# Node stage of layer 2 taken into layer 2's edge loop of a four-layer graph network, one rank of nodes per turn

## The chip, the cores and the metric

The kernel runs on one core of a Trainium2 chip. The metric is the device time of one execution in microseconds, lower is better. The engines are named as in the profile: PE (TensorE matmul), PEld (its weight loads), DVE (VectorE), ACT (ScalarE), POOL (GpSimd), SP (SyncE, which here only issues transfers). A "q" behind a name is that engine's sequencer.

## What is computed

2048 nodes with 512 features, 32768 edges sorted by destination, float32. Four message-passing layers follow each other, each ending in a residual sum and a layer norm:

```python
x = _layernorm(x + _L0_gnn_ref(x, ...))      # weighted sum of projected neighbours
x = _layernorm(x + _L1_gnn_ref(x, ...))      # relu messages, two-layer MLP with batch norm
x = _layernorm(x + _L2_gnn_ref(x, ...))      # the layer of this change
x = _layernorm(x + _L3_gnn_ref(x, ...))      # neighbour mean, two projections, inner layer norm
```

Layer 2, cut to its core:

```python
x0, x1 = _lin_irreps(x0, x1, W_up0, W_up1)           # node projection, before the edges
tpw = h @ W_mlp4 / 8                                 # h: hidden rows of a small MLP of the edge
w1, w2, w3, w4 = jnp.split(tpw, 4, axis=-1)
s0, s1 = x0[sender], x1[sender]
p1 = w1 * s0 * y0
p2 = (w2 * s0)[:, :, None] * y1[:, None, :]
p3 = w3[:, :, None] * s1 * y0[:, None, :]
p4 = w4 * jnp.einsum('eum,em->eu', s1, y1) / SQRT3
msg0 = segment_sum(concat([p1, p4]), receiver)       # 256 columns
msg1 = segment_sum(concat([p2, p3], axis=1), receiver)   # 256 x 3 columns
o0, o1 = _lin_irreps(msg0, msg1, W_out0, W_out1)     # the node stage: 1024 -> 512 columns
out = concat([o0, o1]) / 10
```

So each node has a row of 1024 sums, which the node stage takes to 512 columns, adds to x and normalizes. Layer 3 then gathers the normalized rows of its senders from HBM, so it can't start before the last of them is stored.

## The kernel before

**Tiling.** Nodes are 16 bins of 128 (NT = 16). Edges are put in slots so that two tiles of 128 slots (a group) belong to one bin: 288 tiles, 144 groups, 18 turns of 16 tiles (U = 16, TURNS = 18). The bins stand in rank order, smallest first, so that after 9(k + 1) groups the bin of rank k has all of its edges. A small table `rank_d` gives the bin at a rank; `ranked` (L313 to L316) loads one entry of it into a register of an engine. `turns` writes the first and last turns out and puts the others in a hardware loop.

**One tile of layer 2's edge loop.** POOL gathers the senders' rows (L543) and makes a one-hot matrix of the tile's receivers (L532). ACT starts the dot product (L898) and makes four scaled copies of the one-hot (L902). PE turns the hidden rows of tile T + 2 into weights at the start of step T (L1249, L1250, into bank 4 or 5), and then multiplies the products of tile T by the scaled one-hots (L1266, L1268, L1270, banks 0 to 3). DVE forms the products of tile T + 2 in step T with five instructions (L1672, L1675, L1677, L1679, L1682), and in every second step adds the two banks of a finished group to `acc`, 16 bins of 1024 sums (L1705, two instructions).

**What ties them.** PE's L1249 in step T waits until DVE has the products of tile T (`L2_prod`, L1682). DVE's L1675 for tile T waits for the weights of tile T, which PE makes in step T - 2. DVE's accumulation in an odd step T waits until PE has finished tile T (`L2_seg`, L1270):

```python
wait(pe, sem("L2_prod"), T - 1)          # weights2, T two tiles ahead
nc.tensor.matmul(bank[4 + j % 2][:, :], slots, we_hi[:, :], start=True, stop=False)
...
dve.wait_ge(sem("L2_seg"), T + 1)        # edges2 of DVE, odd steps
v.tensor_tensor(at, at, bank[2 * part + b][:, :], ALU.add)
```

At the start of each turn DVE loads two packed words, the bins of the turn's eight groups, into registers (`bin_registers`).

**The node stage of layer 2** stands behind the loop, in bin order. PE waits for all 144 groups (L1276) and does eight 128x128 matmuls a bin (L1284, 16 instructions a bin in the trace, 256 in all) into banks 4 to 7 in turn. DVE adds the result to x (L1716, L1717), takes the moments (L1721, L1722) and makes scale and shift (L1727, L1728); ACT does the square root (L724) and writes the normalized row (L927). SP stores each bin to `table[2]` (L451). POOL clears `acc` for layer 3 when half of the bins are through PE (L557), waits for all stores and starts layer 3's gathers (L562). ACT also makes layer 3's list of senders (L923). Layer 3's own node stage already runs inside its edge loop, a rank each turn from turn 3 on (L1743, L1746 are its moments on DVE).

Of the kernel before, what the change touches and what calls it, by code (L numbers as in the profile page):

```python
# [20 lines left out]
ALU = mybir.AluOpType  # L21
# [3 lines left out]
P = 128  # L25
N = 2048
D = 512
E = 32768
NT = N // P
# [53 lines left out]

FIRST3 = 5
# [18 lines left out]
def build(nc, a):  # L103
    ctx = ExitStack()
    with ctx:
# [152 lines left out]
        dz = [wbuf[:, at:at + D] for at in (5632, 6144, 7168, 7680)]  # L258
# [8 lines left out]
        s2d.close()  # L267
        iota_b = iota[:, 0:NT]
# [53 lines left out]
        def _(sp):  # L322
# [122 lines left out]
            with sp.Fori(1, TURNS - 1) as i:  # L445
                stack2(i)
            stack2(TURNS - 1)

            for n in range(NT):
                sp.wait_ge(sem("x_norm"), 2 * NT + n + 1)  # L450
                sp.dma_start(table[2][n * P:n * P + P, :], x_res[:, n, :]).then_inc(sem("L2_st"), 16)  # L451
# [12 lines left out]
        def _(pool):  # L464
# [59 lines left out]
            pool.memset(wbuf[:, 0:768], 0.0).then_inc(sem("s_wz"), 1)  # L524
            pool.memset(acc[:, :], 0.0).then_inc(sem("s_az"), 1)
# [29 lines left out]

            pool.wait_ge(sem("L2_mm"), NT // 2)
            pool.memset(acc[:, 0:NT * D], 0.0).then_inc(sem("s_az"), 1)  # L557
# [9 lines left out]
        def _(act):  # L567
# [344 lines left out]

            def edges2(i):
                for j in range(U):
# [4 lines left out]
            turns(act, TURNS, edges2)  # L919


            act.wait_ge(sem("L2_acc"), NG)
            nc.scalar.activation(idx3[:, :], small[:, :, C_SRC], ACT.Copy).then_inc(sem("L3_idx"), 1)  # L923

            def normed2(n):
                act.wait_ge(sem("L2_sh"), n + 1)
                nc.scalar.activation(x_res[:, n, :], dz[n % 4], ACT.Identity, bias=sh0[:, n % 4:n % 4 + 1],  # L927
                                     scale=sc0[:, n % 4:n % 4 + 1]).then_inc(sem("x_norm"), 1)

            for n in range(NT):  # L930
                root(2, n, n % 4)
                if n > 0:
                    normed2(n - 1)
            normed2(NT - 1)


# [59 lines left out]
        def _(pe):  # L996
# [257 lines left out]

            def edges2(i):
                for j in range(U):
                    T = i * U + j
                    weights2(i, j + 2)
                    pe.wait_ge(sem("L2_ohy"), T * 4 + 4)
# [13 lines left out]
            turns(pe, TURNS, edges2)  # L1273


            pe.wait_ge(sem("L2_acc"), NG)  # L1276
            for n in range(NT):
                s = n % 4
                wait(pe, sem("L2_nz"), n - 3)

                for m, (k0, k1) in enumerate(((0, 7), (4, 1), (5, 2), (6, 3))):
                    for r, k in enumerate((k0, k1)):
                        at = n * 2 * D + P * k
                        ins = nc.tensor.matmul(bank[4 + s][:, P * m:P * m + P], acc[:, at:at + P], wo[:, 2 * min(m, 1) + r, :],  # L1284
                                               start=r == 0, stop=r == 1)
                ins.then_inc(sem("L2_mm"), 1)

            pe.wait_ge(sem("L2_nz"), NT)
# [71 lines left out]
        def _(dve):  # L1360
# [332 lines left out]

            def edges2(i):
                regs = bin_registers(bin_d, i)
                for j in range(U):
                    T = i * U + j
                    products2(i, j + 2)
                    if j % 2:
# [8 lines left out]
            turns(dve, TURNS, edges2)  # L1708


            def sum2(n):
                k = n % 4
                z, x = dz[k], x_res[:, n, :]
                dve.wait_ge(sem("L2_mm"), n + 1)
                wait(dve, sem("x_norm"), 2 * NT + n - 3 if n > 3 else 0)
                v.scalar_tensor_tensor(z[:, 0:P], bank[4 + k][:, 0:P], C_OUT, x[:, 0:P], ALU.mult, ALU.add)  # L1716
                v.scalar_tensor_tensor(z[:, P:D].rearrange("p (u m) -> p u m", m=3),  # L1717
                                       bank[4 + k][:, P:D].rearrange("p (m u) -> p u m", m=3), C_OUT,
                                       x[:, P:D].rearrange("p (u m) -> p u m", m=3), ALU.mult, ALU.add).then_inc(sem("L2_nz"), 1)
                dve.wait_ge(sem("L2_nz"), n + 1)  # L1720
                step(v.bn_stats(stats[:, k, :], z))  # L1721
                v.bn_aggr(mv[:, k, :], stats[:, k, :]).then_inc(sem("norm_mv"), 1)  # L1722

            def shift2(n):
                k = n % 4
                dve.wait_ge(sem("norm_std"), NORMS[2] + n + 1)
                step(v.reciprocal(sc0[:, k:k + 1], std[:, k:k + 1]))  # L1727
                v.scalar_tensor_tensor(sh0[:, k:k + 1], mv[:, k, 0:1], -1.0, sc0[:, k:k + 1], ALU.mult, ALU.mult)\  # L1728
                    .then_inc(sem("L2_sh"), 1)

            for n in range(NT):
                sum2(n)
                if n > 0:
                    shift2(n - 1)
# [4 lines left out]
            dve.wait_ge(sem("s_az"), 3)  # L1739
# [110 lines left out]
```

## Time and profile before

| | |
|---|---|
| median of 3 runs | 2631.0 us (2630.87 to 2631.59) |
| the profiled execution, its time | 2631.54 us |
| its span, first to last instruction | 2629.5 us |
| busy: PE, PEld | 2332.3 us (89%), 1463.7 us (56%) |
| busy: DVE, ACT, POOL | 2050.8 us (78%), 1249.8 us (48%), 1636.5 us (62%) |
| mean granted TensorE clock | 0.965 |

Layer 2's edge loop takes the span from some 1526 to 2177 us, its node stage to 2210 us, and layer 3 the rest. Times are microseconds from the first instruction of the span. A busy share counts only what an engine executes. In a timeline row the bracket is the time for which the engine had stood idle before the row, and what the trace takes to have ended it; that attribution is inferred. Ends of matmuls are modelled.

### The profile page before, as it was taken

Reading aid. Unit: us, or ns where it says so; the run is one execution under the profiler, and the core shown is the slowest. Engines: PE = TensorE matmul, PEld = TensorE weight load, DVE = VectorE, ACT = ScalarE, POOL = GpSimd, SP = SyncE. Lnnn points to the kernel's source line nnn. Section 1 sums busy time; section 2 is a strip of 40 time slices with the busy share of each in tenths; the row PEclk is TensorE's granted clock in tenths of the full one; section 3 lists DMA queues with packets and bytes.
Section 4 is the critical chain, followed back from the end, with each engine's and each line's share of the span. In section 5 each row is a group of like instructions: output and inputs, shape, how many; then the busy total and the mean of one; then the engine's idle time right before and its main releaser. Section 6 shows DMA issues by size and latency. Waiting matters only on the chain.

```text
span 2629.5 us, 48898 instructions
## 1 busy us (share of the span) xinstructions
PE 2332.3 (89%) x9788; PEld 1463.7 (56%) x9788; DVE 2050.8 (78%) x4996; ACT 1249.8 (48%) x3293; POOL 1636.5 (62%) x1715
## 2 busy tenths in 40 slices
PE   2877727999957999998999789999999997899998
PEld 1466613444425666654444668888888886344443
DVE  8699935888778999995643579999999996365555
ACT  1488832333244555653231567777777772011111
POOL 4877777777757766662000267777777763777774
PEclk9999968999988999999999889999999998999999
DMA  7522238888866777773000254544544543777776
GB/s 270 161 66 60 62 85 273 291 286 293 280 200 207 219 218 219 218 204 61 0 1 0 94 166 148 152 140 147 152 140 148 152 116 127 225 208 205 203 201 131
DMA packets 222803, 428.86 MB, mean 163 GB/s; under 512 B 100624, under 2 KB 102288, under 8 KB 222608
## 3 DMA queue, kind: packets, MB, share of 16 engines
q0 software_dynamic: 99072, 308.37, 41.1%
q1 hardware_dynamic: 117200, 109.56, 13.2%
q10 hardware_dynamic: 6464, 10.20, 1.2%
q8 instruction: 23, 0.38, 0.1%
q14 instruction: 44, 0.36, 0.0%
HBM read 363.65 MB, written 62.13 MB: 162 GB/s over the span
## 4 chain that ended last, share of the span: by engine, by line
PE 66%; DVE 6%; DMA 5%; issue 3%; ACT 2%; POOL 2%; DVEq 1%; ACTq 0%; SPq 0%; POOLq 0%
PE bank L1266 8%; PE bank L1088 8%; PE bank L1147 6%; PE bank L1268 6%; PE bank L1349 6%; PE bank L1179 4%; PE bank L1166 4%; DMA gath<-nodes,idx 3%; PE bank L1121 3%; PE bank L1122 2%; PE bank L1249 2%; PE bank L1250 2%; PE bank L1069 2%; PE bank L1270 2%; PE bank L1308 2%
## 5 line engine op out<-in xcount | busy, mean ns | idle before, releaser
L543 POOL DMA_INDIRECT gath<-nodes,idx x288 | 295.5, 1026 | 205.2 <-ACT idx L886 98.1
L902 ACT ACTIVATE scaled<-wbuf,slot 128x128 f32<-128x128 f32 x1152 | 364.1, 387 | 0.7 <-PE bank L1270 0.7
L501 POOL DMA_INDIRECT gath<-nodes,idx x288 | 282.4, 981 | 122.8 <-issue 68.4
L562 POOL DMA_INDIRECT gath<-nodes,idx x288 | 280.4, 974 | 121.5 <-PE bank L1349 59.0
L488 POOL DMA_INDIRECT slots_by_dst<-stage_d,drow x256 | 282.0, 1102 | 117.0 <-issue 78.5
L1266 PEld LDWEIGHTS bank<-scaled,prod 128*128 128x128 f32 x2304 | 302.6, 192 | 25.1
L501 POOL DMA_INDIRECT gath<-projected,idx x272 | 263.1, 967 | 85.0 <-issue 53.3
L1266 PE MATMUL bank<-scaled,prod 128*128 128x128 f32 x2304 | 304.4, 275 | 0.0
L1349 PE MATMUL bank<-gath,oh 128*128 128x512 f32 x576 | 285.1, 607 | 20.8 <-DMA gath<-nodes,idx 20.0
L1088 PE MATMUL bank<-gath,small 128*128 128x512 f32 x544 | 264.2, 603 | 11.5 <-issue 5.3
L1508 DVE TENSOR_TENSOR acc<-acc,bank 128x512 f32 x272 | 186.6, 686 | 106.0 <-PE bank L1088 93.7
L1268 PE MATMUL bank<-scaled,prod 128*128 128x384 f32 x576 | 234.2, 488 | 0.0
L1049 PE MATMUL bank<-of_tile,of_lane 128*128 128x272 f32 x1024 | 170.8, 310 | 60.2 <-ACT of_lane L655 60.2
L1147 PE MATMUL bank<-msg,oh 128*128 128x512 f32 x432 | 220.6, 592 | 0.5 <-ACT msg L756 0.5
L1808 DVE TENSOR_TENSOR acc<-acc,bank 128x512 f32 x144 | 98.7, 686 | 148.4 <-PE bank L1349 137.8
L1562 DVE TENSOR_TENSOR msg<-bank,gath 128x512 f32<-128x512 f32 x288 | 191.0, 681 | 29.5 <-PE bank L1122 22.1
L756 ACT ACTIVATE msg<-msg 128x512 f32<-128x512 f32 x216 | 134.2, 632 | 153.8 <-DVE msg L1562 153.8
L898 ACT ACTIVATE dot<-gath,slot 128x128 f32<-128x128 f32 x288 | 115.2, 400 | 187.3 <-DVE prod L1682 186.7
L1121 PE MATMUL bank<-we_hi,rowT 128*128 128x512 f32 x288 | 191.6, 665 | 2.7 <-DVE msg L1562 2.2
L1349 PEld LDWEIGHTS bank<-gath,oh 128*128 128x128 f32 x576 | 105.3, 193 | 158.0 <-issue 147.1
L1049 PEld LDWEIGHTS bank<-of_tile,of_lane 128*128 128x128 f32 x1024 | 142.7, 192 | 88.9 <-DVE of_lane L1452 63.2
L532 POOL TENSOR_SCALAR wbuf<-iota,slot 128x128 f32<-128x128 f32 x288 | 182.1, 632 | 9.4 <-PE bank L1270 0.5
(257 smaller groups left out, 4930.6 us busy)
## 6 DMA issues: line engine op xcount, KB each, us to landing
acc<-slots_by_dst SPq DMA_DIRECT2D x70, 320.0 KB, 4.5
last_parts<-hidden SPq DMA_DIRECT2D x36, 512.0 KB, 3.7
gath<-nodes,idx POOLq DMA_INDIRECT x864, 3.7
slots_by_dst<-pad_d SPq DMA_DIRECT2D x1, 11520.0 KB, 35.4
hidden<-last_hi SPq DMA_DIRECT2D x72, 128.0 KB
hidden<-last_lo SPq DMA_DIRECT2D x72, 128.0 KB
stage_d<-in_edge_attr SPq DMA_DIRECT2D x32, 256.0 KB
nodes<-gath SPq DMA_DIRECT2D x32, 256.0 KB, 2.0
```

The lines of the kernel that those rows point to most:

```text
L488: pool.indirect_dma_start(slots_d, bass.IndirectOffsetOnAxis(ap=drow[:, h, k:k + 1], axis=0), stage_d[:, h, k, :], None).then_inc(sem(f"s_ ...
L501: pool.indirect_dma_start(gath[k][:, :], None, source, bass.IndirectOffsetOnAxis(ap=idx[:, h, k:k + 1], axis=0))\
L543: pool.indirect_dma_start(gath[k][:, :], None, table[1], bass.IndirectOffsetOnAxis(ap=idx[:, h, k:k + 1], axis=0))\
L562: pool.indirect_dma_start(gath[T % H8][:, :], None, table[2], bass.IndirectOffsetOnAxis(ap=idx3[:, T:T + 1], axis=0)).then_inc(sem(f"gath{ ...
L902: nc.scalar.activation(scaled[j % 4][:, m, :], oh2[:, k, :], ACT.Copy, scale=y[:, m:m + 1])\
L1049: ins = nc.tensor.matmul(bank[value][:, 0:ST0], of_lane[j % 4][:, value, :], of_tile[j % 4][:, :], start=isinstance(i, int) and i == 0 and ...
L1088: nc.tensor.matmul(bank[j % 4][:, :], oh0[:, k, :], gath[k][:, :], start=True, stop=True)\
L1121: nc.tensor.matmul(bank[j % 4][:, :], rows, we_hi[:, :], start=True, stop=False)
L1147: nc.tensor.matmul(bank[4 + j // 2 % 2][:, :], oh1[:, j % H8, :].bitcast(F32), msg[j % 4][:, :], start=j % 2 == 0, stop=j % 2 == 1).then_i ...
L1266: nc.tensor.matmul(bank[b][:, P * c:P * c + P], q[:, 1 + c, :], o[:, 0, :], start=first and c == 0, stop=last and c == 3, skip_group_check ...
L1268: nc.tensor.matmul(bank[2 + b][:, 0:3 * P], q[:, 0, :], o[:, 1:4, :], start=first, stop=False, skip_group_check=True)
L1349: nc.tensor.matmul(at, oh3[:, k, :], gath[k][:, :], start=first, stop=last).then_inc(sem("L3_seg"), 1)
```

## The change

Layer 2's node stage goes into the edge loop. From turn 3 on, turn i handles rank k = i - 3, so ranks 0 to 14 are done in turns 3 to 17, and rank 15 behind the loop. Five turns instead of one are written out ahead of the hardware loop (FIRST2 = 5). In a turn:

- ACT loads the rank's bin, after step 1 copies the bin's 1024 sums to `kept` (`keep2`), and after step 4 clears them in `acc` from a tile of zeros (`clear2`). After step 12 it does the square root, after step 15 the normalized row.
- PE does two of the eight matmuls in each of the steps 5 to 8, behind the weights of tile j + 2, from `kept` into bank 6.
- DVE loads the rank's bin behind the turn's eight bins; in step 10 it does the sum and moments (`sum2`) behind the products of tile 12, and in step 14 scale and shift (`shift2`).
- SP stores the rank of turn i - 4 behind that turn's loads of hidden rows.
- POOL's clearing of `acc` behind the loop goes away; POOL fills `zeros` once before the loop.

Cut to its core (the tail after the loop on each engine does rank 15 the same way; ACT there also makes layer 3's list between `clear2` and the square root):

```diff
+FIRST2 = 5
-        dz = [wbuf[:, at:at + D] for at in (5632, 6144, 7168, 7680)]
+        z2, zeros, kept = wbuf[:, 5632:6144], wbuf[:, 6144:6656], wbuf[:, 7168:8192]
...
+            def store_rank2(k):
+                n = ranked(mybir.EngineType.SP, rank_d, k)
+                sp.wait_ge(sem("x_norm"), 2 * NT + k + 1)
+                sp.dma_start(table[2][bass.ds(n * P, P), :], x_flat[:, bass.ds(n * D, D)]).then_inc(sem("L2_st"), 16)
...
+            with sp.Fori(4, TURNS) as i:
+                stack2(i)
+                store_rank2(i - 4)
+            store_rank2(NT - 2)
+            store_rank2(NT - 1)
...
+            pool.memset(zeros, 0.0).then_inc(sem("s_wz"), 1)
...
-            pool.wait_ge(sem("L2_mm"), NT // 2)
-            pool.memset(acc[:, 0:NT * D], 0.0).then_inc(sem("s_az"), 1)
...
+            def keep2(k, n):
+
+                act.wait_ge(sem("L2_acc"), NG // NT * (k + 1))
+                wait(act, sem("L2_mm"), k)
+                nc.scalar.activation(kept, acc[:, bass.ds(n * (2 * D), 2 * D)], ACT.Copy).then_inc(sem("L2_kept"), 1)
+
+            def clear2(k, n):
+                act.wait_ge(sem("L2_kept"), k + 1)
+                gate(act)
+                at = acc[:, bass.ds(n * (2 * D), 2 * D)].rearrange("p (h d) -> p h d", h=2)
+                nc.scalar.activation(at, expand(zeros, 1, 2), ACT.Copy).then_inc(sem("L2_clear"), 1)
...
                     scaled2(i, j + 3)
+                    if j == 1 and started:
+                        keep2(k, n)
+                    if j == 4 and started:
+                        clear2(k, n)
+                    if j == 12 and started:
+                        root(2, k, 0)
+                    if j == 15 and started:
+                        normed2(k, n)
...
+            def nodes2(k, m):
+
+                if m == 0:
+                    pe.wait_ge(sem("L2_kept"), k + 1)
+                    wait(pe, sem("L2_z"), k)
+                for r, at in enumerate(((0, 7), (4, 1), (5, 2), (6, 3))[m]):
+                    ins = nc.tensor.matmul(bank[6][:, P * m:P * m + P], kept[:, P * at:P * at + P], wo[:, 2 * min(m, 1) + r, :],
+                                           start=r == 0, stop=r == 1)
+                if m == 3:
+                    ins.then_inc(sem("L2_mm"), 1)
...
                     weights2(i, j + 2)
+                    if 5 <= j < 9 and (not isinstance(i, int) or i >= 3):
+                        nodes2(i - 3, j - 5)
...
+            def sum2(k, n):
+                dve.wait_ge(sem("L2_mm"), k + 1)
+                wait(dve, sem("x_norm"), 2 * NT + k)
+                x = x_flat[:, bass.ds(n * D, D)]
+                v.scalar_tensor_tensor(z2[:, 0:P], bank[6][:, 0:P], C_OUT, x[:, 0:P], ALU.mult, ALU.add)
...
+                dve.wait_ge(sem("L2_z"), k + 1)
+                v.bn_stats(stats[:, 0, :], z2).then_inc(sem("L2_bs"), 1)
+                dve.wait_ge(sem("L2_bs"), k + 1)
+                gate(dve)
+                v.bn_aggr(mv[:, 0, :], stats[:, 0, :]).then_inc(sem("norm_mv"), 1)
...
                 regs = bin_registers(bin_d, i)
+                started = not isinstance(i, int) or i >= 3
+                if started:
+                    n = ranked(mybir.EngineType.DVE, rank_d, i - 3)
                 for j in range(U):
                     T = i * U + j
                     products2(i, j + 2)
+                    if j == 10 and started:
+                        sum2(i - 3, n)
+                    if j == 14 and started:
+                        shift2(i - 3)
...
-            dve.wait_ge(sem("s_az"), 3)
+            dve.wait_ge(sem("L2_clear"), NT)
```

## Rows read from the trace of the kernel before

**Rows 1.** Windows view, 100 us inside layer 2's loop: busy by engine, PEclk, DMA share, GB/s.

```profile
1800.00:1900.00 100.00, 100.00 (x626) 84.04 (x626) 98.40 (x267) 70.89 (x236) 73.88 (x89) 1.00 0.48 142
```

**Rows 2.** Timeline round a turn boundary of layer 2's loop: start us, length us, engine, line.

```profile
1853.22 0.48 PE L1249 MATMUL bank<-we_hi,last_parts 128*128 128x512 f32 x1
...
1855.45 0.48 PE L1249 MATMUL bank<-we_hi,last_parts 128*128 128x512 f32 x1
...
1855.91 0.47 DVE L1672 SCALAR_TENSOR_TENSOR dot<-gath,slot,dot 128x128 f32<-128x128 f32 x1 [0.52 <-PE bank L1270]
...
1857.47 0.27 DVE L1682 SCALAR_TENSOR_TENSOR prod<-dot,bank 128x128 f32<-128x128 f32 x1
...
1857.80 0.50 PE L1249 MATMUL bank<-we_hi,last_parts 128*128 128x512 f32 x1
...
1860.05 0.48 PE L1249 MATMUL bank<-we_hi,last_parts 128*128 128x512 f32 x1
...
1862.06 0.27 DVE L1682 SCALAR_TENSOR_TENSOR prod<-dot,bank 128x128 f32<-128x128 f32 x1
...
1862.38 0.50 PE L1249 MATMUL bank<-we_hi,last_parts 128*128 128x512 f32 x1
...
1891.81 0.46 DVE L1672 SCALAR_TENSOR_TENSOR dot<-gath,slot,dot 128x128 f32<-128x128 f32 x1 [0.54 <-PE bank L1270]
```

**Rows 3.** Timeline, first and last product instruction of that turn's tile 9, and PE's step 9.

```profile
1870.79 0.34 DVE L1672 SCALAR_TENSOR_TENSOR dot<-gath,slot,dot 128x128 f32<-128x128 f32 x1
...
1872.11 0.27 DVE L1682 SCALAR_TENSOR_TENSOR prod<-dot,bank 128x128 f32<-128x128 f32 x1
...
1873.53 0.48 PE L1249 MATMUL bank<-we_hi,last_parts 128*128 128x512 f32 x1
```

**Rows 4.** Timeline near the end of layer 2's loop, an accumulation that waits.

```profile
2167.00 0.38 PE L1270 MATMUL bank<-wbuf,prod 128*128 128x128 f32 x2
...
2167.14 0.48 PE L1249 MATMUL bank<-we_hi,last_parts 128*128 128x512 f32 x1
...
2167.68 1.28 DVE L1705 TENSOR_TENSOR acc<-acc,bank 128x512 f32 x2 [0.21 <-issue]
```

**Rows 5.** Timeline of the node stage, from the last accumulation on.

```profile
2175.66 1.28 DVE L1705 TENSOR_TENSOR acc<-acc,bank 128x512 f32 x2 [2.24 <-PE bank L1270]
...
2177.00 28.85 PE L1284 MATMUL bank<-wbuf,acc 128*128 128x128 f32 x256 [1.64 <-DVE acc L1705]
...
2179.09 0.29 DVE L1716 SCALAR_TENSOR_TENSOR wbuf<-bank,x_res 128x128 f32<-128x128 f32 x1 [2.14 <-PE bank L1284]
...
2180.82 0.29 ACT L724 ACTIVATE std<-mv,eps_ln 128x1 f32<-128x1 f32 x1 [1.85 <-DVE mv L1722]
...
2180.87 0.29 DVE L1716 SCALAR_TENSOR_TENSOR wbuf<-bank,x_res 128x128 f32<-128x128 f32 x1
...
2182.73 0.29 DVE L1716 SCALAR_TENSOR_TENSOR wbuf<-bank,x_res 128x128 f32<-128x128 f32 x1
...
2208.64 0.29 ACT L724 ACTIVATE std<-mv,eps_ln 128x1 f32<-128x1 f32 x1 [0.80 <-DVE mv L1722]
...
2208.88 1.52 ACT L927 ACTIVATE x_res<-wbuf,sh,sc 128x512 f32<-128x512 f32 x2
...
2213.19 1.02 POOL L562 DMA_INDIRECT gath<-nodes,idx  x1 [14.65 <-DMA nodes<-x_res]
```

**Rows 6.** Timeline of DVE in layer 3's loop, from L1743.

```profile
2432.09 0.69 DVE L1743 BATCH_NORM_STATS2 st<-acc 128x6 f32<-128x512 f32 x1
...
2432.93 0.18 DVE L1746 BATCH_NORM_AGGREGATE mv<-st 128x2 f32<-128x6 f32 x1
...
2433.39 0.69 DVE L1808 TENSOR_TENSOR acc<-acc,bank 128x512 f32 x1 [0.28 <-issue]
```

**Rows 7.** Line L315 (a rank's bin into a register), DVE's sequencer.

```profile
L315 DVEq TENSOR_LOAD <-rank_d x16: 303/310/324, 2280.1 to 2616.1; - x16
```

**Rows 8.** Waits of ACT in layer 2's loop, 1600 to 2150 us.

```profile
ACT dot L898 <- DVE prod L1682: 160.2, 153, 1.7
```

More of the change, by code:

```diff
@@ L444, in _ @@
             load(beta3, a["beta"], "s_dense")
-            with sp.Fori(1, TURNS - 1) as i:
-                stack2(i)
[L447 to L451, printed above, removed]
+            def store_rank2(k):
+                n = ranked(mybir.EngineType.SP, rank_d, k)
+                sp.wait_ge(sem("x_norm"), 2 * NT + k + 1)
+                sp.dma_start(table[2][bass.ds(n * P, P), :], x_flat[:, bass.ds(n * D, D)]).then_inc(sem("L2_st"), 16)
+            for i in range(1, 4):
+                stack2(i)
+            with sp.Fori(4, TURNS) as i:
[3 more added lines that the diff above has]
+            store_rank2(NT - 1)
             sp.wait_ge(sem("L3_seg"), U)
@@ L911, in _, with normed2 @@
                 scaled2(0, T)
+            def keep2(k, n):
[7 more added lines that the diff above has]
+                nc.scalar.activation(at, expand(zeros, 1, 2), ACT.Copy).then_inc(sem("L2_clear"), 1)
+            def normed2(k, n):
+                act.wait_ge(sem("L2_sh"), k + 1)
+                nc.scalar.activation(x_flat[:, bass.ds(n * D, D)], z2, ACT.Identity, bias=sh0[:, 0:1], scale=sc0[:, 0:1])\
+                    .then_inc(sem("x_norm"), 1)
             def edges2(i):
+                k = i - 3
+                started = not isinstance(i, int) or i >= 3
+                if started:
+                    n = ranked(mybir.EngineType.Activation, rank_d, k)
                 for j in range(U):
@@ L917, in edges2 @@
                     scaled2(i, j + 3)
-            turns(act, TURNS, edges2)
-            act.wait_ge(sem("L2_acc"), NG)
-            nc.scalar.activation(idx3[:, :], small[:, :, C_SRC], ACT.Copy).then_inc(sem("L3_idx"), 1)
[L925 to L934, printed above, removed]
+                    if j == 1 and started:
[6 more added lines that the diff above has]
+                        normed2(k, n)
+            act.wait_ge(sem("s_wz"), 2)
+            turns(act, TURNS, edges2, first=FIRST2)
+            n = ranked(mybir.EngineType.Activation, rank_d, NT - 1)
+            keep2(NT - 1, n)
+            clear2(NT - 1, n)
+            nc.scalar.activation(idx3[:, :], small[:, :, C_SRC], ACT.Copy).then_inc(sem("L3_idx"), 1)
+            root(2, NT - 1, 0)
+            normed2(NT - 1, n)
             def root3(k, second):
@@ L1271, in edges2 @@
                                      skip_group_check=True).then_inc(sem("L2_seg"), 1)
-            turns(pe, TURNS, edges2)
+            turns(pe, TURNS, edges2, first=FIRST2)
+            for m in range(4):
+                nodes2(NT - 1, m)
             pe.wait_ge(sem("L2_acc"), NG)
[L1277 to L1288, printed above, removed]
+            pe.wait_ge(sem("L2_z"), NT)
             def own_turn3(k):
@@ L1706, in edges2 @@
                         ins.then_inc(sem("L2_acc"), 1)
[L1708 to L1734, printed above, removed]
+            turns(dve, TURNS, edges2, first=FIRST2)
+            n = ranked(mybir.EngineType.DVE, rank_d, NT - 1)
+            sum2(NT - 1, n)
             shift2(NT - 1)
             dve.wait_ge(sem("x_norm"), 3 * NT)
-            dve.wait_ge(sem("s_az"), 3)
+            dve.wait_ge(sem("L2_clear"), NT)
             dve.wait_ge(sem("s_dense"), 16 * 6)
```

11 lines of the change are left out of this document (added).

## The prediction, made before the change was built or run

> **What bounds the kernel now.** I read the windows view of layer 2's loop first. In 100 us PE is busy for all 100.00, DVE for 98.40, ACT for 70.89 [rows 1]. Taken by themselves these shares say PE, with DVE close behind. So I read next, in the timeline, what each step of PE waits for. PE's L1249 opens a step; without a wait two of them are 2.23 us apart (1853.22 to 1855.45), and 16 such steps would be 35.7 us. Behind a turn boundary they are longer: 1855.45, 1857.80, 1860.05, 1862.38 are 2.35, 2.25 and 2.33 us apart [rows 2]. In both long ones DVE's L1682 ends just ahead: 1857.47 + 0.27 = 1857.74 against 1857.80, and 1862.06 + 0.27 = 1862.33 against 1862.38 [rows 2]. That is the semaphore by which PE waits for the products of its own tile. The modelled ends of the matmuls cover these stalls, so the busy share doesn't show them. They come in every turn: DVE's first product of a turn starts at 1855.91 and again at 1891.81, a turn of 35.90 us, 0.2 more than 16 free steps of PE [rows 2]. **DVE sets the pace**, by a hair. It stands idle only at the boundary, 0.52 to 0.54 us [rows 2]; the trace names PE as the cause, but at that moment DVE's sequencer is loading the turn's bins into registers, so I count it as DVE's own work. There is no slack on DVE in which something could be hidden.
>
> How far ahead DVE may get matters too. Call lead the time from the end of a tile's products to PE's step of that tile. It is near zero for tiles 2 and 4 of a turn [rows 2] and 1873.53 - 1872.38 = 1.15 us for tile 9 [rows 3], about the most that it reaches. The upper bound is the accumulation: at 2167.68 DVE starts it 0.30 us after the modelled end of the tile's last matmul (2167.38) and 0.54 us after PE's next step began (2167.14), after an idle 0.21 [rows 4]. As the accumulation of tile T stands behind the products of T + 2, the lead for an odd tile can't exceed one step less 0.54, that is 2.23 - 0.54 = 1.69 us, without DVE waiting.
>
> **What goes away.** The node stage lies bare on the path: the last accumulation ends at 2175.66 + 1.28 = 2176.94, PE's 256 matmul instructions take 28.85 us from 2177.00 on, DVE does one bin each 1.86 us (2180.87 to 2182.73), and the last normalized row is finished at 2208.88 + 1.52 = 2210.40 [rows 5]. That is 33.46 us. POOL's gathers for layer 3 start at 2213.19, released by the last store [rows 5], so what follows the last row stays as it is, only earlier. POOL's clearing of the sums is over by then and pays nothing.
>
> Rank 15 keeps a tail. Copy of 1024 sums on ACT: not in the trace; two 512-wide ones take 1.52 us together at L927 [rows 5]; below that is one of them, 0.8, and above both, 1.6; I take 1.2, as a wider instruction pays its start once. PE's eight products to DVE's first sum: 2177.00 to 2179.09, 2.1. Sum and moments to the square root: 2179.09 to 2180.82, 1.7, plus 0.1 as in layer 3's loop (below). Square root to the end of the row: 2208.64 to 2210.40, 1.8 [rows 5]. Together 6.9, with a handoff 7.0. Clearing and the list of senders run on ACT beside PE and DVE. **Saved behind the loop: 33.5 - 7.0 = 26.5 us.**
>
> **What the loop gains, per turn, for 15 turns.**
> PE: 28.85 / 16 = 1.80 us, 0.45 in each of steps 5 to 8 [rows 5]. A PE turn of its own is then 35.7 + 1.8 = 37.5.
> DVE, node work: 1.86 a bin [rows 5]. In layer 3's loop the same pair of moments goes from 2432.09 to 2432.93 (0.84) and lets the next instruction start at 2433.39, after 0.28 idle [rows 6]. In the node stage these are 0.73 and 0.10, so a bin inside a loop costs 0.11 + 0.36 more, and about 0.1 for the separate scale and shift: 2.4 together. Bounds 1.86 and 2.8.
> DVE, the rank's register: a load of 0.31 [rows 7] on a sequencer that already holds DVE up at this boundary by 0.52, with the address ahead of it and the register work behind it, which no row here shows; nearest is the 0.52 of the boundary's own load and register work [rows 2], and I take 0.55. Bounds 0 (if it ran ahead) and 0.7.
> DVE, waits for PE: new. Steps 5 to 8 grow by 1.80 us while DVE has no added work until step 10, so the lead grows by that. Tile 9: 1.15 + 4 x 0.45 = 2.95, where a step of 2.68 allows 2.68 - 0.54 = 2.14: DVE waits 0.8 in its accumulation. Tile 11: about 1.2 + 1.8 - 0.8 = 2.2, where 1.69 is allowed: 0.5 more. Then sum2 takes over 2 us at once: tile 13, even from the highest lead, would have 1.2 + 1.8 - 1.3 - 2.1, below zero, so PE stalls, the lead restarts at nothing, and scale, shift and the register load stall PE again at tiles 2 and 4. DVE loses 1.3 to PE, and PE can't use what it gained. Bounds 0 and 1.6.
> So a turn grows by 2.4 + 0.55 + 1.3, rounded 4.3, to some 40.2 us, against 37.5 for PE alone. 15 x 4.3 = 64.5.
>
> ACT adds per turn about 1.2 + 1.2 (copy, clear), 0.3 and 0.8 [rows 5], and a register load, some 4 us. It waits 160.2 us for DVE in 550 us, 10.4 a turn [rows 8]; that hides it. If that cover were gone, each late `dot` or `scaled` would be late for DVE or PE by the same. The Sqrt's table load moves from behind the loop into turn 3, under the same cover. SP's wait for the row of rank i - 4 stands ahead of the hidden rows of turn i + 1, but ACT has finished that row in turn i - 1: free. The 16 stores are the same and now spread. POOL fills a small tile of zeros ahead of the clearing that it does anyway: under 1 us, once, beside the batch-norm stage.
>
> **Sum.** 64.5 - 26.5 = +38.0 us. The profiled execution has a span of 2629.5 and a time of 2631.54, the median is 2631.0; 2631.0 + 38 = 2669.0.
>
> **Rivals.**
> A. As above: DVE sets the pace and its rhythm clashes with PE's. With the bounds of its terms a turn grows by 3.4 to 5.0: 15 x 3.4 - 26.5 = +24.5 and +48.5, 2655 to 2680. For it: [rows 2, 4]. Against: the lead's ceiling rests on one pattern near the end of the loop. Chance 0.57.
> B. DVE sets the pace, but doesn't wait for PE (its slow products move to other tiles and the lead stays low). A turn grows by 1.9 to 3.2: +2 to +21, 2633 to 2653, middle 2645. Chance 0.21.
> C. PE sets the pace, the other side. What looks like a full DVE contains stretched products: from L1672 to L1682 it is 1.56 us at tile 2 [rows 2] and 1.32 at tile 9 [rows 3]. If steps lengthened by nodes let DVE work unstretched, DVE's added 1.9 to 2.4 fit beside PE's added 1.8. Then a turn is 37.5, 1.6 more than now: 15 x 1.6 - 26.5 = -2.5, 2628.5. It decides when DVE's turn, all included, falls below 37.5, that is when its additions, net of that stretch, come to less than 1.6 us. For it: PE's 100.00 [rows 1]. Against: the two releases [rows 2]. The Trainium skill (Perfetto Trace Analysis, Identifying the Most-Contended Engine) calls matmul busy time a bad measure of how near PE is to its limit and would go by occupancy on DVE: by that rule the sum is A's or B's and not C's, and the trace agrees, with 0.2 us of hidden stall a turn while PE shows 100.00. Chance 0.14.
> D. ACT becomes late: keep and clear, 1.2 each, stand ahead of `scaled`, and no idle is left behind them. Up to 2 us a turn on top of A: 2680 to 2700. Against it: [rows 8]. Chance 0.08.
> That the change doesn't do what it says isn't a rival: the waits above leave it no other order.
>
> **The numbers.** A measurement of this kernel tells changes over 0.2%, 5.3 us. Predicted 2669.0, from A. The range 2633 to 2682 holds A, B and the edge of D, about 8 in 10. Slower by more than 0.2% (above 2636.3): A, D and most of B, 0.83. Within: the lower edge of B and most of C, 0.12. Faster: the rest of C, 0.05.
>
> **What would show it.** In the changed profile: turns of some 40 us between the first products of turns, from turn 4 on, against 35.90; an idle time of DVE ahead of L1705's counterpart in steps 7 and 11 of each turn, with PE as releaser; L1682 ending right ahead of PE's step at tiles 13 or 14, 2 and 4; DVE busy below 98% and PE no longer at 100; the last row finished some 7 us after the last accumulation. Turns of 37.4 us with no stall before L1249 would make it wrong (C); DVE without waits at L1705 would make the third term wrong (B); idle DVE behind ACT's `dot` would be D.

## The result, and the profile after

The changed kernel takes 2663.4 us (median of 4 runs, 2661.5 to 2664.4) against 2630.9 before: a ratio of 1.0129, 95% interval 1.0117 to 1.0142, 32 us slower. The profiled execution has a span of 2659.6 us and a time of 2661.5.

The windows view of the same 100 us as [rows 1] (busy us of PE, PEld, DVE, ACT, POOL, granted clock, DMA share, GB/s):

```profile
1800.00:1900.00 100.00, 96.03 (x612) 81.06 (x611) 92.01 (x255) 70.07 (x220) 67.50 (x82) 1.00 0.46 137
```

PE is at 96.03 instead of 100.00, DVE at 92.01 instead of 98.40: both have more work in the loop and both are less busy. So each waits, for the other engine or, as the next rows show, for its own sequencer.

The timeline round a turn boundary, to hold against [rows 2] (L1700, L1710, L1761, L1275 are the old L1672, L1682, L1705, L1249):

```profile
1869.62 1.28 DVE L1761 TENSOR_TENSOR acc<-acc,bank 128x512 f32 x2
...
1870.20 0.48 PE L1275 MATMUL bank<-we_hi,last_parts 128*128 128x512 f32 x1
...
1872.32 0.47 DVE L1700 SCALAR_TENSOR_TENSOR dot<-gath,slot,dot 128x128 f32<-128x128 f32 x1 [1.42 <-issue]
...
1873.77 0.27 DVE L1710 SCALAR_TENSOR_TENSOR prod<-dot,bank 128x128 f32<-128x128 f32 x1
...
1874.10 0.51 PE L1275 MATMUL bank<-we_hi,last_parts 128*128 128x512 f32 x1 [1.43 <-DVE prod L1710]
...
1912.34 0.47 DVE L1700 SCALAR_TENSOR_TENSOR dot<-gath,slot,dot 128x128 f32<-128x128 f32 x1 [1.43 <-issue]
```

A turn is 1912.34 - 1872.32 = 40.02 us where it was 35.90; the turns of the hardware loop have it within 0.03, from its second to its last but one (its first took 39.91, its last 39.56). DVE stands idle for 1.42 us at the boundary instead of 0.52, and now PE's wait can be seen: 1.43 us ahead of L1275, released by L1710. What DVE's sequencer does in that time stands in its own rows, the loads of the bins (L1509) and of the rank's bin (L316) at this boundary:

```profile
L1509 DVEq TENSOR_LOAD <-bin_d x1: 536/536/536, 1870.1 to 1870.1; - x1
...
L316 DVEq TENSOR_LOAD <-rank_d x1: 500/500/500, 1871.3 to 1871.3; - x1
```

The first starts while the accumulation still runs (1869.62 to 1870.90), the second ends at 1871.8, and behind it stand only register operations until DVE's 1872.32.

The timeline of steps 7 to 9 of that turn, to hold against [rows 3, 4], and the accumulation of step 11:

```profile
1888.15 0.28 DVE L1710 SCALAR_TENSOR_TENSOR prod<-dot,bank 128x128 f32<-128x128 f32 x1
...
1888.82 0.48 PE L1275 MATMUL bank<-we_hi,last_parts 128*128 128x512 f32 x1
...
1889.46 1.28 DVE L1761 TENSOR_TENSOR acc<-acc,bank 128x512 f32 x2 [1.03 <-PE bank L1309]
...
1891.49 0.48 PE L1275 MATMUL bank<-we_hi,last_parts 128*128 128x512 f32 x1
...
1894.29 1.28 DVE L1761 TENSOR_TENSOR acc<-acc,bank 128x512 f32 x2 [0.38 <-PE bank L1309]
...
1900.34 1.27 DVE L1761 TENSOR_TENSOR acc<-acc,bank 128x512 f32 x2
```

The products of tile 9 end at 1888.43, PE's step 9 begins at 1891.49: a lead of 3.06 us where it was 1.15. DVE has run into PE: it waits 1.03 us ahead of the accumulation of step 7 and 0.38 ahead of that of step 9, which stand behind the products of tiles 9 and 11. The accumulation of step 11, at 1900.34, has no wait. (Where the prediction's list of signs and the expectations below name steps 7 and 11, the second wait is this one of step 9.)

The same turn, DVE's node work in steps 10 and 14 and the first product instruction behind each, to hold against [rows 5, 6]:

```profile
1897.01 0.28 DVE L1726 SCALAR_TENSOR_TENSOR wbuf<-bank,x_res 128x128 f32<-128x128 f32 x1
...
1897.79 0.69 DVE L1731 BATCH_NORM_STATS2 stats<-wbuf 128x6 f32<-128x512 f32 x1
...
1898.63 0.18 DVE L1734 BATCH_NORM_AGGREGATE mv<-stats 128x2 f32<-128x6 f32 x1
...
1898.81 0.35 DVE L1700 SCALAR_TENSOR_TENSOR dot<-gath,slot,dot 128x128 f32<-128x128 f32 x1
...
1907.61 0.15 DVE L1738 RECIPROCAL sc<-std 128x1 f32<-128x1 f32 x1
...
1908.12 0.35 DVE L1700 SCALAR_TENSOR_TENSOR dot<-gath,slot,dot 128x128 f32<-128x128 f32 x1
```

From 1897.01 to 1898.81 is 1.80 us in one piece, and DVE goes on without an idle. Scale and shift take another 0.51 (1907.61 to 1908.12), so the node work occupies DVE for 2.31 us a turn.

The timeline behind the loop, to hold against [rows 5]; and the windows view of PE's part of it:

```profile
2227.12 1.28 DVE L1761 TENSOR_TENSOR acc<-acc,bank 128x512 f32 x2 [1.05 <-PE bank L1309]
...
2228.53 1.06 ACT L921 ACTIVATE wbuf<-acc 128x1024 f32 x1 [1.52 <-DVE acc L1761]
...
2229.64 3.42 PE L1287 MATMUL bank<-wbuf 128*128 128x128 f32 x16 [2.82 <-ACT wbuf L921]
...
2233.20 0.29 DVE L1726 SCALAR_TENSOR_TENSOR wbuf<-bank,x_res 128x128 f32<-128x128 f32 x1 [4.80 <-PE bank L1287]
...
2235.97 0.81 ACT L931 ACTIVATE x_res<-wbuf,sh,sc 128x512 f32 x1 [0.63 <-DVE sh L1741]
...
2239.86 1.02 POOL L566 DMA_INDIRECT gath<-nodes,idx  x1 [29.98 <-DMA nodes<-x_res]
```

```profile
2229.60:2233.10 3.50, 3.42 (x16) 3.12 (x16) 0.00 (x0) 1.63 (x2) 0.00 (x0) 0.57 0.00 0
```

The last row is finished at 2236.78, 8.38 us after the last accumulation (2228.40), where it took 33.46. The last rank's 16 matmul instructions took 3.42 us at a mean granted clock of 0.57 (most of them at the lower level, 1.2 GHz), after PE had stood idle for 2.8 us.

**Where the time went.** From PE's first product of the loop to the last accumulation: 647.65 us before (1529.29 to 2176.94), 704.57 after (1523.83 to 2228.40), +56.9. Behind the loop -25.1. What is left, -5.5 us ahead of the loop and +3.7 in layer 3, is nearly all in parts that the change doesn't touch. No run ties these two to the change: the start of the loop lies between 1523 and 1533 us in the profiles of the other runs, and layer 3 takes 419 to 424 us in them, against 419.1 before and 422.8 after. Sum +30, the difference of the spans.

### The profile page after: what moved, and what is told of

Read it like the earlier page. It is cut to its first block, busy times and chain, and to the rows that moved or that the text cites. A ratio compares the mean times of both kernels' runs of the same rounds, so it can differ in the third digit from the quotient of the medians.

```text
span 2659.6 us, 48933 instructions
## 1 busy us (share of the span) xinstructions
PE 2333.9 (88%) x9788; PEld 1466.9 (55%) x9788; DVE 2047.9 (77%) x4996; ACT 1276.8 (48%) x3325; POOL 1628.9 (61%) x1715
## 4 chain that ended last, share of the span: by engine, by line
PE 61%; DVE 10%; issue 5%; DMA 4%; ACT 2%; DVEq 2%; POOL 1%; ACTq 0%; SPq 0%; POOLq 0%
PE bank L1114 8%; PE bank L1305 6%; PE bank L1173 6%; PE bank L1377 6%; PE bank L1307 5%; PE bank L1205 4%; PE bank L1192 4%; PE bank L1147 3%; DMA gath<-nodes,idx 3%; PE bank L1148 2%; PE bank L1095 2%; PE bank L1336 2%; PE bank L1275 2%; PE bank L1343 2%; PE bank L1276 2%
## 5 line engine op out<-in xcount | busy, mean ns | idle before, releaser
L1536 DVE TENSOR_TENSOR acc<-acc,bank 128x512 f32 x272 | 186.9, 687 | 103.3 <-PE bank L1114 90.4
L1840 DVE TENSOR_TENSOR acc<-acc,bank 128x512 f32 x144 | 98.8, 686 | 153.8 <-PE bank L1377 145.2
L1761 DVE TENSOR_TENSOR acc<-acc,bank 128x512 f32 x288 | 184.0, 679 | 22.5 <-PE bank L1309 21.8
```

## The experiments

Twelve runs. Each is compared with the kernel before in the same session; its median there was 2634.1 for the first four and 2629 for the others. A "turn" is the distance between the first products of turns 9 and 10. M is the theory of the prediction's rival A, with the three terms as measured in the changed kernel: node work, register load, waits for PE.

### Is DVE the pace, and are the three terms separate?

`e2_pe_light`:

```diff
                     if 5 <= j < 9 and (not isinstance(i, int) or i >= 3):
-                        nodes2(i - 3, j - 5)
+                        if j == 8:
...
+                            nc.tensor.matmul(bank[6][:, 0:P], kept[:, 0:P], wo[:, 0, :], start=True, stop=True)\
+                                .then_inc(sem("L2_mm"), 1)
```

> Leaves out, in turns 3 to 17, seven of PE's eight matmuls of a rank (one stays in step 8, for its semaphore), so ranks 0 to 14 get a wrong sum. DVE and ACT do all of theirs. Theory M: PE's turn is 35.7 + 0.2, DVE's is 35.9 + 1.8 + 0.9 = 38.6 without waits: the lead no longer builds up, the waits in steps 7 and 11 go, and a turn is 38.5 to 38.8 us; about 1.4 x 13 = 18 us less than the changed kernel, 2645. Rival R1 (PE sets the pace): 35.9 to 36.2 a turn, 2605. Rival R2 (no coupling): 40.0 a turn.

Timeline, DVE's first products of two turns:

```profile
1869.14 0.47 DVE L1704 SCALAR_TENSOR_TENSOR dot<-gath,slot,dot 128x128 f32<-128x128 f32 x1 [1.42 <-issue]
...
1907.77 0.47 DVE L1704 SCALAR_TENSOR_TENSOR dot<-gath,slot,dot 128x128 f32<-128x128 f32 x1 [1.42 <-issue]
```

A turn of 38.63 us; 2642.5 in its one run. PE had 1.6 us less to do and the turn fell by 1.39, which is what DVE had waited in steps 7 and 9 (1.41); no row of that turn shows such a wait. DVE alone needs 38.6, above PE's 37.5. R1 and R2 fall.

`e3_dve_light`:

```diff
                 regs = bin_registers(bin_d, i)
-                if started:
-                    n = ranked(mybir.EngineType.DVE, rank_d, i - 3)
...
                     if j == 10 and started:
-                        sum2(i - 3, n)
+                        dve.wait_ge(sem("L2_mm"), i - 3 + 1)
+                        gate(dve)
+                        v.bn_aggr(mv[:, 0, :], stats[:, 0, :]).then_inc(sem("norm_mv"), 1)
```

> Leaves out, in turns 3 to 17, DVE's sum, moments and register load of a rank (one aggregate of old moments and one 1-wide shift stay, for their semaphores), so ranks 0 to 14 get a wrong row. PE and ACT do all of theirs. Theory M: DVE's turn is 35.9 + 0.4, under PE's 35.7 + 1.8 = 37.5; PE sets the pace in steps 5 to 8 and DVE's own weak points (tiles 2 and 4) are covered: 37.5 to 37.7 us a turn and about 2626 to 2630. This is the floor of rival C of the prediction. If ACT's added copies held anything up, it would show here as turns well above 37.7, with DVE idle behind ACT's dot.

```profile
1867.88 0.35 DVE L1699 SCALAR_TENSOR_TENSOR dot<-gath,slot,dot 128x128 f32<-128x128 f32 x1 [0.69 <-PE bank L1308]
...
1905.32 0.38 DVE L1699 SCALAR_TENSOR_TENSOR dot<-gath,slot,dot 128x128 f32<-128x128 f32 x1 [0.71 <-PE bank L1308]
```

A turn of 37.44 us, PE's own. This is the floor that rival C needed, and it wasn't reached by the change: DVE's additions are far over the 1.6 us at which C would have decided. The whole came to 2634.6 in one run, against 2634.1 for the kernel before; 2626 to 2630 was expected, a miss. In its profile the loop is 22.2 us longer than before and the tail 25.5 shorter, a gain of 3.3; what took it back is 3.7 us ahead of the loop and 2.7 in layer 3, which the change doesn't reach and which move by as much between runs. So even with PE alone setting the pace the change is worth some 3 us, less than one run can tell.

`e5_act_light`:

```diff
-                    if j == 1 and started:
-                        keep2(k, n)
-                    if j == 4 and started:
-                        clear2(k, n)
```

> The changed kernel, but in turns 3 to 17 ACT's copy and clearing of the sums are left out (PE multiplies what stands in the buffer; ranks 0 to 14 get a wrong row and layer 3 starts from sums that aren't cleared). Theory M: ACT has some 8 us idle a turn, so its copies cost nothing: turns stay at 39.9 to 40.1 us, waits of DVE in steps 7 and 11 stay; only the tail is the same. Rival D of the prediction (ACT's copies stand ahead of the scaled one-hots and make them late): turns of 38 us or less.

```profile
1874.25 0.47 DVE L1697 SCALAR_TENSOR_TENSOR dot<-gath,slot,dot 128x128 f32<-128x128 f32 x1 [1.43 <-issue]
...
1914.29 0.46 DVE L1697 SCALAR_TENSOR_TENSOR dot<-gath,slot,dot 128x128 f32<-128x128 f32 x1 [1.43 <-issue]
```

Turns of 40.04 us, the waits of 1.03 and 0.38 in their places, 2663.0 in one run. ACT's copies (1.04 us each) cost nothing; rival D falls.

### The register load

`e1_rank_behind_acc`:

```diff
-                if started:
-                    n = ranked(mybir.EngineType.DVE, rank_d, i - 3)
                 for j in range(U):
                     T = i * U + j
+                    if j == 10 and started:
+                        n = ranked(mybir.EngineType.DVE, rank_d, i - 3)
                     products2(i, j + 2)
```

> One move: DVE loads the rank's bin at the start of step 10, right behind an accumulation, instead of behind the turn's eight bins. Theory M (DVE sets the pace; a turn of 40.0 us is 35.9 + about 1.8 of node work + 0.9 of register load at the boundary + 1.4 of waits for PE in steps 7 and 11): the sequencer loads while the 1.28 us accumulation runs, so the 0.9 goes and a turn of the hardware loop is 39.1 to 39.3 us; 15 ranks, 11 to 13 us, about 2651. Rival R1 (PE sets the pace): turns stay at 40.0, no change within 3 us. Rival R3 (the load costs its time wherever it stands, as it holds up the sequencer): no change either, and an idle of 0.9 us moves to step 10.

```profile
1874.44 0.35 DVE L1700 SCALAR_TENSOR_TENSOR dot<-gath,slot,dot 128x128 f32<-128x128 f32 x1 [0.51 <-issue]
...
1913.48 0.35 DVE L1700 SCALAR_TENSOR_TENSOR dot<-gath,slot,dot 128x128 f32<-128x128 f32 x1 [0.51 <-issue]
```

A turn of 39.04 us, idle at the boundary back to 0.51; 2655.0 (2652.6 to 2656.5), ratio 1.0081 (1.0064 to 1.0097). The load costs 0.9 us at the boundary and almost nothing behind an accumulation of 1.28 us. M, as expected, with a turn a hair below the 39.1 to 39.3 named; the rest of the slowdown is still there, with waits of 0.78 and 0.17 in steps 7 and 9.

`e8_before_bins` asks the same of the kernel before:

```diff
-                regs = bin_registers(bin_d, i)
                 for j in range(U):
                     T = i * U + j
                     products2(i, j + 2)
+                    if j == 0:
+                        regs = bin_registers(bin_d, i)
```

> The kernel before with one move: in layer 2's loop DVE loads the bins of the turn's eight groups behind the products of the turn's first step. Theory M: DVE's turn falls from 35.90 by 0.5, under PE's 35.65, the stalls of PE at tiles 2 and 4 go; 0.25 us x 17 turns = 4 us, a ratio of 0.9984 to the kernel before. Rival (PE sets the pace there as its busy share of 100 says, or the idle is a wait for PE): 1.0000. This would be a version that beats both kernels by a little.

A miss: 2630.2, ratio 1.0001 (0.9992 to 1.0010), turns of 35.9. The register load's own row, and DVE's timeline around it:

```profile
L1481 DVEq TENSOR_LOAD <-bin_d x1: 521/521/521, 1855.3 to 1855.3; - x1
```

```profile
1855.51 0.27 DVE L1682 SCALAR_TENSOR_TENSOR prod<-dot,bank 128x128 f32<-128x128 f32 x1
...
1856.55 0.42 DVE L1672 SCALAR_TENSOR_TENSOR dot<-gath,slot,dot 128x128 f32<-128x128 f32 x1 [0.77 <-ACT dot L898]
```

The load starts at 1855.3, when DVE is at the fourth of the five product instructions; the fifth, L1682, is at 1855.51. The sequencer had not run five instructions ahead but about one. So the idle only moved, from the boundary to the instruction after L1682 (0.77 us). The rival's reason isn't supported either: the named releaser changed with the place of the load (ACT's L898 here, PE's L1270 before), the idle stayed with the load.

`e10_before_words`, therefore, covers half of the load by an accumulation:

```diff
-                regs = bin_registers(bin_d, i)
+                regs = bin_registers(bin_d, 2 * i, 1)
                 for j in range(U):
                     T = i * U + j
+                    if j == 8:
+                        regs = regs + bin_registers(bin_d, 2 * i + 1, 1)
```

> The kernel before with one move: in layer 2's loop the second word of bins is loaded at step 8 behind an accumulation, the first stays at the boundary. Theory M: DVE's turn of 35.90 falls by 0.2 to PE's 35.65 to 35.7 and the stalls of PE at tiles 2 and 4 shrink; 3 to 4 us in all, ratio 0.9985. Rival: 1.0000 (PE sets the pace).

```profile
1850.95 0.35 DVE L1672 SCALAR_TENSOR_TENSOR dot<-gath,slot,dot 128x128 f32<-128x128 f32 x1 [0.15 <-issue]
...
1886.59 0.35 DVE L1672 SCALAR_TENSOR_TENSOR dot<-gath,slot,dot 128x128 f32<-128x128 f32 x1 [0.20 <-issue]
```

A turn of 35.64 us, which is PE's, with an idle at the boundary of 0.15 to 0.20 instead of 0.52; 2626.2 (11 runs) against 2629.4, ratio 0.9986 (0.9977 to 0.9995). Taking 0.3 us off DVE sped up a kernel whose PE was busy for 100.00 of 100 us, by 0.14% (interval 0.05 to 0.23%). So DVE set the pace there, by 0.3 us a turn, and this version is faster than both kernels.

### The clash of rhythms

`e4_sum_next_turn` (ACT's square root and row in steps 4 and 7; the last turn also does its own rank as before):

```diff
+                    if j == 2 and before:
+                        n = ranked(mybir.EngineType.DVE, rank_d, i - 4)
                     products2(i, j + 2)
-                    if j == 10 and started:
-                        sum2(i - 3, n)
-                    if j == 14 and started:
-                        shift2(i - 3)
+                    if j == 2 and before:
+                        sum2(i - 4, n)
+                    if j == 6 and before:
+                        shift2(i - 4)
```

> DVE does sum and moments of a rank in step 2 of the next turn, ahead of PE's matmuls of the next rank in steps 5 to 8, and scale and shift in step 6; square root and row on ACT in steps 4 and 7; the last rank of the loop as before in the last turn; the register load behind an accumulation as in the run before. PE's and DVE's work per turn is the same. Theory M: DVE falls behind first and PE's longer steps let it catch up, the lead stays under its ceiling of 1.7 to 2.1 us, the waits of 1.03 and 0.38 us in steps 7 and 11 go, and with the register load hidden a turn is 37.8 to 38.2 us; against the changed kernel 2.0 us x 14 = 26 to 31 us less, 2633 to 2638. Rival R2 (the waits are only a symptom, DVE's work adds up to 39 us anyway): 39.1 to 39.3 a turn, as in the run before, about 2651. Rival R1: 37.5 and 2629.

```profile
1868.96 0.35 DVE L1705 SCALAR_TENSOR_TENSOR dot<-gath,slot,dot 128x128 f32<-128x128 f32 x1 [0.79 <-PE bank L1314]
...
1874.98 0.27 DVE L1731 SCALAR_TENSOR_TENSOR wbuf<-bank,x_res 128x128 f32<-128x128 f32 x1
...
1875.15 0.48 PE L1280 MATMUL bank<-we_hi,last_parts 128*128 128x512 f32 x1
...
1878.43 0.51 PE L1280 MATMUL bank<-we_hi,last_parts 128*128 128x512 f32 x1 [0.80 <-DVE prod L1715]
...
1881.47 0.50 PE L1280 MATMUL bank<-we_hi,last_parts 128*128 128x512 f32 x1
...
1907.82 0.35 DVE L1705 SCALAR_TENSOR_TENSOR dot<-gath,slot,dot 128x128 f32<-128x128 f32 x1 [0.80 <-PE bank L1314]
```

A turn of 38.86 us, 2651.2 (2649.2 to 2655.8), ratio 1.0075 (1.0058 to 1.0092). Neither as expected: better than e1 by only 0.2 us a turn. The wait of step 7 is gone and that of step 9 is 0.40, but DVE's 1.8 us now fall where the lead is at its floor, and PE pays: step 4 takes 3.28 us (1875.15 to 1878.43) where 2.23 are free, step 5 takes 3.04 where 2.67 are free, since it holds two of the node matmuls. That is 1.4 us in the two, and 38.86 less PE's 37.4. (The 0.81 that the next expectation gives for the second step holds 0.45 of PE's own work.) A stall of PE has simply taken the place of the waits of DVE. I formed theory S: what costs is not the step that a lump of work is put in, but its size: 1.8 us in one piece would take up the whole room of 1.7 to 2.1 us between the floor and the ceiling of the lead, so that one of the two engines waits wherever it is put.

`e6_spread` (the same split on ACT; SP as in the changed kernel):

```diff
-                        nodes2(i - 3, j - 5)
+                        at_steps = (5, 6, 7, 8) if isinstance(i, int) and i == TURNS - 1 else (5, 8, 11, 14)
+                        if j in at_steps:
+                            nodes2(i - 3, at_steps.index(j))
...
+                    if j == 2 and before:
+                        sum2(i - 4, n)
+                    if j == 6 and before:
+                        stats2(i - 4)
+                    if j == 10 and before:
+                        shift2(i - 4)
```

> All of the node work of a turn spread over it: PE's four pairs of matmuls in steps 5, 8, 11, 14; DVE, for the rank of the turn before, the two sums in step 2, the moments in step 6, scale and shift in step 10, square root and row on ACT in steps 8 and 11; DVE's rank register behind an accumulation. Theory S (the clash is one of lumps: 1.8 us at a stretch, on PE or on DVE, are more than the distance between the lead's floor of 0 and its ceiling of 1.7 to 2.1 allows): no lump is over 1.0 us, the stalls of PE in the two steps behind DVE's lump (1.05 and 0.81 in the run that moved all of DVE's work to step 2) fall below 0.5 in all, and a turn is 37.9 to 38.3 us, 10 to 13 us less than that run. Rival: each turn simply costs 38.8 to 39.1, whatever the order, since the sum of the waits of both engines stays.

2716.7 us, ratio 1.0335 (1.0319 to 1.0351), turns of 43.2 to 45.5 us: neither. The view of waits over turns 4 to 16:

```profile
PE bank L1280 <- DMA last_parts<-hidden: 41.9, 11, 5.4
```

PE waits for the load of the hidden rows; the kernel before and the changed one show no such wait here. SP's queue is in order: with ACT's row finished only in step 11 of turn i, SP stood at the store of that row, and the load of the next turn's hidden rows was queued behind it. `e7_spread_bins`, the same with the register load placed as in e8, had the same fault:

> As e6_spread, and DVE loads the bins of the turn's eight groups behind the products of the turn's first step instead of ahead of them. Theory: the 0.5 us for which DVE stands idle at the boundary is its sequencer's, and goes when five queued instructions cover it; a turn is 37.6 to 37.9 us, 4 to 7 us less than e6_spread in all 17 turns. Rival, by the profile's own attribution (DVE waits there for PE's L1309, whatever it loads): nothing changes.

2711.2 us, most turns between 42 and 45; it tells nothing about its own question. `e11_spread_sp` mends the queue:

```diff
-            with sp.Fori(4, TURNS) as i:
+            with sp.Fori(5, TURNS) as i:
                 stack2(i)
-                store_rank2(i - 4)
+                store_rank2(i - 5)
```

> As e6_spread, but SP stores in turn i the rank of turn i - 5 (its row is finished in turn i - 1) instead of that of turn i - 4, whose row ACT finishes in step 11 of turn i. Theory: e6_spread was slow only because SP stood at that store's wait while the hidden rows of the next turn were queued behind it, and PE waited for them, up to 5.5 us a turn; with the wait satisfied ahead, the turn is theory S's 37.9 to 38.3 us, 2636 to 2643. Rival: PE's wait for the hidden rows stays, and turns of 43 to 45 us, since the DMA itself is late.

```profile
1871.20 0.35 DVE L1708 SCALAR_TENSOR_TENSOR dot<-gath,slot,dot 128x128 f32<-128x128 f32 x1 [0.74 <-PE bank L1317]
...
1909.54 0.35 DVE L1708 SCALAR_TENSOR_TENSOR dot<-gath,slot,dot 128x128 f32<-128x128 f32 x1 [0.75 <-PE bank L1317]
```

A turn of 38.34 us, 2640.6 (5 runs), ratio 1.0039 (1.0026 to 1.0052). Theory S, at the upper edge of what it expected. Spreading took 0.52 us off e4's turn: DVE's wait of 0.40 is gone, and DVE alone sets the pace, with PE's steps opening 0.05 to 0.06 us behind DVE's products six times in the turn. PE's and DVE's work were spread in one run, so their shares are not told apart. The wait at SP alone had cost 76 us.

`e12_spread_words`:

```diff
-                regs = bin_registers(bin_d, i)
+                regs = bin_registers(bin_d, 2 * i, 1)
...
+                    if j == 8:
+                        regs = regs + bin_registers(bin_d, 2 * i + 1, 1)
```

> As e11_spread_sp, and DVE loads only the first of the turn's two words of bins at the boundary, the second at step 8 behind an accumulation. Theory (register loads cost what of them isn't covered by the accumulation in front): the idle of 0.5 to 0.8 us at the boundary falls by 0.2, and the turn by 0.0 to 0.2, to no less than PE's 37.45; 0 to 4 us less than e11_spread_sp. Rival: no change, since the two engines' rhythms now set the turn.

```profile
1864.65 0.35 DVE L1708 SCALAR_TENSOR_TENSOR dot<-gath,slot,dot 128x128 f32<-128x128 f32 x1 [0.18 <-issue]
...
1902.07 0.35 DVE L1708 SCALAR_TENSOR_TENSOR dot<-gath,slot,dot 128x128 f32<-128x128 f32 x1 [0.18 <-issue]
```

A turn of 37.42 us, PE's floor, with the boundary idle down to 0.18; 2630.8 (10 runs), ratio 1.0004 (0.9995 to 1.0013). The turn fell by 0.92 us and the time by 9.8 where 0.0 to 0.2 and 0 to 4 were expected: the direction was right, the size a miss. The idle fell by 0.56, not 0.2; it had been 0.69 to 0.80 at this boundary in e3, e4 and e11, with the same load that shows 0.52 in the kernel before, and why is open. With 0.6 us less there DVE no longer falls to the floor of the lead anywhere (0.37 us is the least in the turn). All of the node work is in the loop, neither engine waits for the other, and the time is the kernel before's: of the forms tried here the best, and still no gain. There is hardly one to be had: PE, at 37.42 a turn against the 35.63 that its steps take in e10, has 1.8 us a turn more, 15 x 1.8 = 27 us in all, and the stretch behind the loop gave back 25. Against e10, which has the same move of the second word and no node work in the loop, e12 is 4.6 us slower.

### The tail

`e9_pe_kept_busy`:

```diff
             turns(pe, TURNS, edges2, first=FIRST2)
+            for _ in range(13):
+                nc.tensor.matmul(bank[7][:, 0:P], ident[:, :], ident[:, :], start=True, stop=True)
             for m in range(4):
                 nodes2(NT - 1, m)
```

> The changed kernel with 13 idle 128x128 matmuls of the identity on PE between the last edge tile and the last rank's node matmuls, which fill the 3.0 us in which PE waits for ACT's copy. Nothing of the result changes. Theory: the last rank's 16 matmul instructions took 3.42 us instead of 1.80, at a mean granted clock of 0.62, because PE had stood idle before; kept busy they take 1.8 to 2.0 us and the last row is finished 6.7 to 7.0 us after the last accumulation instead of 8.4. Rival: the 3.42 us are a property of reading the fresh copy, and stay.

```profile
2233.06 1.28 DVE L1763 TENSOR_TENSOR acc<-acc,bank 128x512 f32 x2 [1.05 <-PE bank L1309]
...
2235.58 2.05 PE L1287 MATMUL bank<-wbuf 128*128 128x128 f32 x16
...
2240.54 0.81 ACT L931 ACTIVATE x_res<-wbuf,sh,sc 128x512 f32 x1 [0.63 <-DVE sh L1743]
```

```profile
2233.70:2238.00 4.30, 3.93 (x34) 3.63 (x32) 0.87 (x4) 2.70 (x3) 0.00 (x0) 1.00 0.16 61
```

The 16 instructions take 2.05 us at a granted clock of 1.00, and the last row is finished at 2241.35, 7.01 us after the last accumulation (2234.34). So the 1.4 us were the clock after PE's idle, and not the reading of the fresh copy; both figures are a hair beyond what the theory gave. It is too little for the run's time (2663.7) to show.

## Why the prediction was right, and where it missed, point by point

The direction, the pace-setting engine and the waits were right; 32 us came for the 38 predicted. That the size came out so close is in part luck, as the sum of a turn shows below.

- **DVE sets the pace now.** Right: e2, e3 and e10 show it from three sides. e2 and e3 show it for the changed kernel, e10 for the one before, where it held by 0.3 us a turn. The Trainium skill (Perfetto Trace Analysis, Identifying the Most-Contended Engine) says that the busy share of matmuls is not a good measure of how close PE is to its limit, and e10 agrees: PE was 100.00 busy in [rows 1], and yet the kernel got faster when DVE alone was relieved.
- **DVE's idle at the boundary is its own register load, not a wait for PE.** Right, against the trace's attribution: it grew to 1.42 us with a second load and fell to 0.15 with half a load.
- **Lead and ceiling.** Right: the waits stand behind the products of tiles 9 and 11 as worked out, 1.03 and 0.38 us for 0.8 and 0.5, 1.41 in all for 1.3. These products are made in steps 7 and 9; the list of signs takes tile 11 for step 11, where no wait stands.
- **Stalls of PE at tiles 13 or 14, 2 and 4.** Right for 14 (step 13 lasted 3.04 us) and 2 (1.43 us of visible wait); at tile 4 there is none any more.
- **Node work on DVE, 2.4 us a turn.** Near, 2.31 by its rows. The idle of 0.28 behind the moments in [rows 6], carried over from layer 3's loop, didn't come: a product instruction follows there at once. But the turn grew by less than that: 40.02 - 35.90 - 1.41 - 0.90 = 1.81, below the lower bound of 1.86. The other 0.5 us came out of DVE's edge work: without boundary idle, waits and node work DVE's turn is 35.36 us before and 34.87 after. That is the stretch of the products that rival C names; rival A put it at nothing.
- **Register load, 0.55.** Too low, 0.90, beyond its upper bound of 0.7. The load itself took 0.50 here against the 0.31 of [rows 7].
- **The sum of a turn** was 4.12 for 4.3, by luck in part: a load 0.35 too small and waits 0.1 too small stand against the 0.5 that the sum left out and node work 0.1 too high. In the total the loop grew by 56.9 us for 64.5: the turns that are written out cost less (PE's steps of turns 3 and 4 add to 38.2 and 38.5 us, against 35.9 before), and the last has no boundary behind it.
- **The tail**, 7.0 us predicted, 8.4 measured; e9 shows the missing term, the clock of PE after its idle. With it gone the sum of 7.0 is met.
- **The other engines** cost nothing, as predicted: e5 for ACT. SP's wait was free in this change because the row was finished a turn ahead; e6 shows what it costs when that isn't so.
- **Rivals.** B fell (the waits came, and e2 removed them). C fell for this change, where DVE's additions come to 1.81 + 0.90 us after the stretch is taken off, and 1.6 was its limit. But its floor is real: e3 reaches 37.4 a turn without DVE's node work, and e12 with all of it, in 2630.8 us where C had 2628.5. D fell (e5).

## What to carry to other kernels

Before moving work into a loop to hide it, find out whether the loop has room on each engine that gets work, and not by PE's busy share: look at whether the releasing instruction of the other engine ends right ahead of each step. Ask also what the sum would be if nothing waited: here PE's added 27 us alone were more than the 25 to be saved. Where two engines pace each other over a buffer of two tiles, the placing of added work counts beside its sum: the same node work cost 4.1 us a turn at first and 1.5 in e12. Of the 2.6 between them, 1.0 came with the move of the rank's register load (e1) and 0.9 with that of half of the bins' load (e12 against e11); 0.2 with the work in another step (e4) and 0.5 with its spreading (e11). And each wait put into an in-order queue (SP's here) has to be satisfied before the queue gets there.

## What the runs showed of the hardware that was not expected

- DVE's sequencer ran about one instruction ahead of the datapath in this loop (the load of e8 starts 0.2 us ahead of the instruction that stands before it), so a register load hides behind an accumulation of 1.28 us and not behind five short instructions with waits (e1, e10 against e8).
- A one-word register load by DVE took 0.30 and 0.31 us as the boundary's only load in e10 and e12. Behind the two-word load of the changed kernel it took 0.31 and 0.32 in turns 3 and 4 and 0.45 to 0.56 in the later turns of layer 2, and 0.31 to 0.32 again in layer 3's loop. What makes it longer is open.
- After 2.8 us of idle PE's next 3.5 us had a mean granted clock of 0.57; with idle matmuls in the gap it was 1.00 (e9), and so it was in the kernel before, behind an idle of 1.64 us [rows 5].
